# A four-layer sequence model rewritten from whole batches in lockstep to eight interleaved parts of 512 tokens

### Which function is being tuned?

```python
# layer 1: 256 inner channels, 16 states
u = silu(causal_conv4(x_in) + conv_b);  dt = softplus(dt_low @ W_dt + b_dt)
h = exp(dt * A[n]) * h + dt * u * B[t, n]        # for each channel and state, over all tokens
y[t] = sum_n h[n] * C[t, n] + u * D;             out = (y * silu(z)) @ W_out
# layer 2: 8 experts of 336, the best two of each token
w, sel = top_k(x @ router_w, 2);  w = softmax(w)
out += cw[:, e] * ((a * silu(g)) @ W2[e] + b2[e])   # a, g = split(x @ W1[e] + b1[e])
# layer 3: 16 heads of 8, phi = elu + 1
kv = decay_scan(phi(k) * v);  ks = decay_scan(phi(k))
o = phi(q) * kv / clip(sum_head(phi(q) * ks));   g = sigmoid(o @ Wgate.T + bgate)
out = (g * o + (1 - g) * v) @ Wout.T
# layer 4: 8 experts of 512, the best one, rank below 256
out = residual + weight * (gelu(dispatch @ wi[e]) @ wo[e])[top1, slot]
```

### What was edited?

The unit of work becomes a part of 512 tokens of one batch, 8 parts in all. A table of offsets places the stages of a part in time: every engine runs through 229 steps, and in each step does the work of every part whose offset falls there. The scans of part b hold 16 steps, one state and two channel halves each; its layer 2 begins some 29 steps after its first scan, its attention 65 and its dispatch 87 steps after. In the second part of a batch the scan begins from states kept of the first. C is no longer a scalar of a token: the states are multiplied by a C row that is broadcast over partitions, the products of one channel half by GpSimd and of the other by VectorE, and TensorE adds them up in PSUM by a product with the identity. ScalarE writes the decay into PSUM. The convolution becomes four products on TensorE. Layer 2 is computed for the two chosen experts alone: each token's row is scattered to DRAM twice by expert, in tiles of 80 rows of one expert, 20 tiles a part; a tile's weights are loaded by an expert number that is read from memory, its products are f32, the bias is added by a bf16 product, and the outputs are gathered from DRAM. Layers 3 and 4 compute the same as before, in parts of 512 tokens.

```diff
-    HALF = 512
...
+    H = 512
+    NT = H // P
+    PARTS = T // H
+    NB = BATCH * PARTS
...
+    TR = 80
+    NTL = (2 * H + E * (TR - 1)) // TR
...
+    SCAN0 = 15
+    D_F, D_E, D_C, D_G = 18, 29, 65, 87
+    PAIR0 = 10
+    PAIR_AT = [PAIR0 + p * 8 // 5 for p in range(NP)]
...
+        yacc = ps[:, 0:2, :]
+        dA = ps[:, 2:4, :]
...
+        def parts_at(t, begin):
+            return [(b, t - scan_at(b) - begin) for b in range(NB)]
...
+        def by_dve(n, h):
+            return h == 1
...
+            def load_weights(b, i):
...
+                e = sp.value_load(emap[0:1, b % 2, i:i + 1], min_val=0, max_val=E - 1)
+                sp.dma_start(w1_s[:, j % W1R, :], w1[bass.ds(e, 1)].rearrange("o h i -> (o h) i"))\
+                    .then_inc(w_loaded[j % W2R], 16)
+                sp.dma_start(w2_s[:, j % W2R, :, :], w2[bass.ds(e, 1)].rearrange("o (j p) d -> p (o j) d", p=IC))\
...
-        def pool_loop(pool, i, k):
...
-                for nn in range(2 if i is not None else 0):
...
-                    for h in range(NH):
-
-                        pool.wait_ge(scan_done, (i * E + e) * SCANS + 2 * nn + h + 1)
-                        if isinstance(e, int) and e == 0 and nn == 0:
-                            pool.wait_ge(dtu_ready, NH * i + h + 1)
-                        for b in range(NB):
-                            last = nc.gpsimd.tensor_tensor(
-                                bx[:, 2 * nn + h, b * HALF:(b + 1) * HALF], dtu[:, h, b * HALF:(b + 1) * HALF],
-                                b_rep[:, slot, b * HALF:(b + 1) * HALF], ALU.mult)
-                        last.then_inc(bx_ready, 1)
...
+            def inputs_of_scan(b, n):
...
+                for h in range(NH):
+                    g = unit(b, n, h)
+                    if g >= UR:
+                        pool.wait_ge(scan_done, g - UR + 1)
+                    G.tensor_tensor(bx[:, g % UR, :], dtu[:, b % 2, h, :], bc[:, m % BCR, 0, :], ALU.mult)\
...
+            def outputs_of_scan(b, n):
+                m = b * N + n
+                for h in range(NH):
+                    if by_dve(n, h):
+                        continue
+                    g = unit(b, n, h)
+                    pool.wait_ge(scan_done, g + 1)
+                    if g >= UR:
+                        pool.wait_ge(acc_done, g - UR + 1)
+                    G.tensor_tensor(hc[:, g % UR, :], hs[:, g % UR, :], bc[:, m % BCR, 1, :], ALU.mult)\
+                        .then_inc(hc_pool, 1)
...
+                    for c in range(2):
+                        G.indirect_dma_start(
+                            out=xs_dram[b % 2],
+                            out_offset=bass.IndirectOffsetOnAxis(ap=slot[:, b % 4, c, k:k + 1], axis=0),
+                            in_=xn_f[:, k, :], in_offset=None, bounds_check=NTL * TR - 1, oob_is_err=False)\
...
+                    for c in range(2):
+                        G.indirect_dma_start(
+                            out=got[:, c, k, :], out_offset=None, in_=ys_dram[b % 2],
+                            in_offset=bass.IndirectOffsetOnAxis(ap=slot[:, b % 4, c, k:k + 1], axis=0),
+                            bounds_check=NTL * TR - 1, oob_is_err=False).then_inc(gathered, 16)
...
+                for b, k in parts_at(t, -1):
+                    if 0 <= k < N:
+                        inputs_of_scan(b, k)
+                for b, k in parts_at(t, D_E):
+                    experts(b, k)
+                for b, k in parts_at(t, D_C):
+                    attention(b, k)
+                for b, k in parts_at(t, 1):
+                    if 0 <= k < N:
+                        outputs_of_scan(b, k)
+                for b, k in parts_at(t, D_G):
+                    dispatch(b, k)
...
-            def decays(new, ms):
...
-                    S.activation(dA[:, m, :], dt[:, h, :], ACT.Exp, scale=neg_a[:, h, bass.ds(e * 2 + nn, 1)])\
-                        .then_inc(exp_ready, 1)
...
+            def decays(b, n, h):
+                g = unit(b, n, h)
...
+                S.activation(dA[:, g % 2, :], dt[:, b % 2, h, :], ACT.Exp, scale=neg_a[:, h, n:n + 1])\
+                    .then_inc(exp_ready, 1)
...
-                for part in range(2):
-
-                    for n, (w, x_) in enumerate(((w1_lo, x1_hi), (w1_hi, x1_lo), (w1_hi, x1_hi))):
-                        last = mm(pm[0:IC, 2 * (c % 2) + part, :],
-                                  one_pass(w[:, ee, part * I + jj * IC:part * I + (jj + 1) * IC]),
-                                  one_pass(x_[:, tb * HALF:(tb + 1) * HALF]), start=(n == 0), stop=(n == 2))
...
-                    for tt in range(2):
-                        for h in range(NH):
-                            last = nc.tensor.transpose(
-                                pz[:, q % 2, tt * DI + h * P:tt * DI + (h + 1) * P],
-                                hs[:, 2 * nn + h, (2 * q + tt) * P:(2 * q + tt + 1) * P], ident)
-                    last.then_inc(hT_ready, 1)
...
+            def add_outputs(b, n):
...
+                    wait_hc(pe, g + 1)
+                    mm(yacc[:, h, :], ident, hc[:, g % UR, :], start=False, stop=(n == N - 1)).then_inc(acc_done, 1)
...
+            def gate_up(b, k):
...
+                    which = sel[:, b % 2, i:i + 1].to_broadcast([BK, TR])
+                    tokens = xgT[:, (b * (NTL // TG) + i // TG) % 2, i % TG * TR:(i % TG + 1) * TR]
+                    for part, bank in ((1, gate_of(j)), (0, up_of(j))):
+                        for jj in range(NJ):
+                            at = part * I + jj * IC
+                            o_ = bank[:, jj * TR:(jj + 1) * TR]
+                            mm(o_, w1_s[:, j % W1R, at:at + IC], tokens, start=True, stop=False)
+                            last = mm(o_, bias_s[:, at:at + IC], which, start=False, stop=True)
...
-            def scan(new, m):
...
-                V.tensor_tensor_scan(hs[:, m, :], dA[:, m, :], bx[:, m, :], 0.0, ALU.mult, ALU.add)\
-                    .then_inc(scan_done, 1)
...
-            def add_state(new, qs):
...
-                    for tt in range(2):
-                        t = 2 * q + tt
-                        last = V.scalar_tensor_tensor(
-                            out=acc[:, t, :], in0=pz[:, q % 2, tt * DI:(tt + 1) * DI],
-                            scalar=c_tok[:, t, bass.ds(e * 2 + nn, 1)], in1=acc[:, t, :],
-                            op0=ALU.mult, op1=ALU.add)
-                    last.then_inc(hT_used, 1)
...
+            def scan(b, n, h):
...
+                before = 0.0 if first_part(b) else carry[:, n, h:h + 1]
...
+                V.tensor_tensor_scan(hs[:, g % UR, :], dA[:, g % 2, :], bx[:, g % UR, :], before, ALU.mult, ALU.add)\
+                    .then_inc(scan_done, 1)
...
+            def outputs_of_scan(b, n):
...
+                    dve.wait_ge(scan_done, g + 1)
+                    if g >= UR:
+                        dve.wait_ge(acc_done, g - UR + 1)
+                    V.tensor_tensor(hc[:, g % UR, :], hs[:, g % UR, :], bc[:, (b * N + n) % BCR, 1, :], ALU.mult)\
+                        .then_inc(hc_dve, 1)
```

More of the change, by code:

```diff
@@ L210, in build_program @@
[L210 to L221, removed]
+        xn_ready = {n: sem(f"xn_ready_{n}") for n in LN if n != "moe_again"}
@@ L231, in build_program @@
         scan_done = sem("scan_done")
[L232 to L239, removed]
+        carried = sem("carried")
+        hc_dve = sem("hc_by_dve")
+        hc_pool = sem("hc_by_pool")
+        acc_done = sem("acc_done")
@@ new lines, in build_program @@
+        y3_ready = sem("y3_ready")
+        gap_ready = sem("gap_ready")
+        gexp_ready = sem("gap_exp_ready")
+        both_ready = sem("both_ready")
+        weights_ready = sem("token_weights_ready")
+        slot_ready = sem("slot_ready")
+        emap_ready = sem("emap_ready")
+        sel_ready = sem("sel_ready")
+        xs_scattered = [sem(f"xs_scattered{n}") for n in range(2)]
+        xg_loaded = [sem(f"xg_loaded{n}") for n in range(2)]
+        w_loaded = [sem(f"w_loaded{n}") for n in range(W2R)]
@@ new lines, in build_program, with side_bank, fill, filled @@
+        side_no = {f: n for n, f in enumerate(f for t in range(STEPS) for f in side_fills(t))}
+        def side_bank(name, b):
+            return ps[:, 6 + side_no[name, b] % 2, :]
+        def fill(pe, name, b):
+            n = side_no[name, b]
+            if n >= 2:
+                pe.wait_ge(side_read[n % 2], n // 2)
+            return side_bank(name, b)
+        def filled(eng, name, b):
+            n = side_no[name, b]
+            eng.wait_ge(side_filled[n % 2], n // 2 + 1)
+            return side_bank(name, b)
@@ new lines, in has_read, with after_read, tiles, first_part @@
+        def has_read(name, b):
+            return side_read[side_no[name, b] % 2]
+        def after_read(eng, name, b):
+            n = side_no[name, b]
+            eng.wait_ge(side_read[n % 2], n // 2 + 1)
+        def tiles(bank, w=D):
```

(170 more changed lines are left out.)

1744 lines of the change are left out of this document (791 added, 953 removed).

### What did one profiled run look like?

The page is one execution under the profiler, slowest core; times in us unless marked ns, Lnnn a source line. Parts: engine busy times, 40 slices in busy tenths (PEclk is TensorE's granted clock), DMA queues, the critical chain, the costliest instruction groups (busy, mean ns, idle before and its releaser), DMA issues.

```text
span 1302.6 us, 17070 instructions
## 1 busy us (share of the span) xinstructions
PE 945.6 (73%) x4876; PEld 717.8 (55%) x4876; DVE 1002.9 (77%) x2033; ACT 572.0 (44%) x670; POOL 729.5 (56%) x406
## 2 busy tenths in 40 slices
PE   2634445678989868888888586888887779995436
PEld 1223335346767753666776444677766457783326
DVE  3289998539999997699999994999999934447411
ACT  1532220366565614755655246565661342232332
POOL 3099992039998503599983031999882341111324
PEclk9655556769999977799999876899998679997569
DMA  3211110023131100231220003132213121100011
GB/s 127 66 55 59 62 51 1 0 83 93 54 96 54 42 1 3 81 97 52 93 85 12 1 0 99 49 97 64 80 40 110 37 68 38 32 16 0 23 52 53
DMA packets 49510, 69.18 MB, mean 53 GB/s; under 512 B 4893, under 2 KB 35086, under 8 KB 49328
## 3 DMA queue, kind: packets, MB, share of 16 engines
q1 hardware_dynamic: 47264, 64.44, 16.7%
q0 software_dynamic: 2192, 4.10, 0.9%
HBM read 62.07 MB, written 9.75 MB: 55 GB/s over the span
## 4 chain that ended last, share of the span: by engine, by line
PE 39%; DVE 31%; issue 13%; POOL 6%; ACT 3%; DVEq 2%; DMA 1%; ACTq 0%; POOLq 0%
PE pm L972 12%; DVE acc L1330 8%; PE pz L1003 7%; PE pw L987 7%; DVE big L1314 5%; POOL big L497 5%; DVE x L1358 2%; PE pw L799 2%; DVE act_s L1344 2%; PE pw L810 1%; PE pz L827 1%; ACT sg L744 1%; PE pm L799 1%; PE pm L946 1%; DVE chan L1131 1%
## 5 line engine op out<-in xcount | busy, mean ns | idle before, releaser
L497 POOL TENSOR_TENSOR big<-chan,b_rep 128x512 f32<-128x512 f32 x256 | 516.4, 2053 | 158.0 <-DVE chan L1144 88.7
L1314 DVE TENSOR_TENSOR_SCAN big<-big 128x1024 f32<-128x1024 f32 x128 | 332.9, 2601 | 16.5 <-POOL big L497 9.6
L1003 PE MATMUL pz<-consts_s,big 128*128 128x128 f32 x1024 | 183.2, 322 | 153.2 <-DVE big L1314 86.5
L1003 PEld LDWEIGHTS pz<-consts_s,big 128*128 128x128 f32 x1024 | 137.8, 163 | 202.8 <-DVE acc L1330 86.8
L1330 DVE SCALAR_TENSOR_TENSOR acc<-pz,c_tok,acc 128x256 f32<-128x256 f32 x512 | 213.7, 467 | 7.2 <-PE pz L1003 7.0
L744 ACT ACTIVATE sg<-pm,b_s 112x512 f32<-112x512 f32 x192 | 127.9, 687 | 196.0 <-PE pm L972 195.2
L972 PE MATMUL pm<-x_hi,w_lo 128*112 128x512 f32 x384 | 172.7, 450 | 31.9 <-DVE act_s L1344 17.9
L987 PE MATMUL pw<-w_s,act_s 112*128 112x128 f32 x1536 | 182.0, 275 | 2.0 <-DVE act_s L1344 2.0
L987 PEld LDWEIGHTS pw<-w_s,act_s 112*128 112x128 f32 x1536 | 179.2, 192 | 6.3 <-issue 2.6
L734 ACT ACTIVATE big<-chan,neg_a 128x1024 f32<-128x1024 f32 x128 | 141.6, 1143 | 93.4 <-DVE big L1314 91.7
L1344 DVE SCALAR_TENSOR_TENSOR act_s<-pm,b_s,sg 112x512 f32<-112x512 f32 x192 | 138.3, 739 | 50.6 <-ACT sg L744 50.6
(11 more groups left out here) (228 smaller groups left out, 1115.3 us busy)
## 6 DMA issues: line engine op xcount, KB each, us to landing
b_rep<-bT_scratch SPq DMA_DIRECT2D x64, 512.0 KB, 5.5
w_s<-in_w SPq DMA_DIRECT2D x33, 336.0 KB, 3.2
w_s<-in_w SPq DMA_DIRECT2D x32, 168.0 KB, 3.2
dispatch_scratch<-big POOLq DMA_DIRECT2D x1, 2064.0 KB, 9.2
big<-dispatch_scratch SPq DMA_DIRECT2D x8, 258.0 KB, 3.1
xt<-in_x SPq DMA_DIRECT2D x4, 512.0 KB, 6.1
x<-in_x SPq DMA_DIRECT2D x4, 512.0 KB, 4.9
out_y<-rows SPq DMA_DIRECT2D x4, 512.0 KB, 3.4
```

Of the source, the lines that this page charges most:

```text
L497: last = nc.gpsimd.tensor_tensor(bx[:, 2 * nn + h, b * HALF:(b + 1) * HALF], dtu[:, h, b * HALF:(b + 1) * HALF], b_rep[:, slot, b * HALF:( ...
L1003: last = nc.tensor.transpose(pz[:, q % 2, tt * DI + h * P:tt * DI + (h + 1) * P], hs[:, 2 * nn + h, (2 * q + tt) * P:(2 * q + tt + 1) * P] ...
L1314: V.tensor_tensor_scan(hs[:, m, :], dA[:, m, :], bx[:, m, :], 0.0, ALU.mult, ALU.add)\
```

### What were the times without the change?

| | before |
|---|---|
| median of 3 runs | 1302.38 us |
| profiled execution, its own time | 1305.36 us |
| its span in the profile | 1302.6 us |
| TensorE busy | 945.6 us (73%) |
| VectorE busy | 1002.9 us (77%) |
| GpSimd busy | 729.5 us (56%) |
| ScalarE busy | 572.0 us (44%) |
| chain that ended last | PE 39%, DVE 31%, issue 13%, POOL 6%, ACT 3% |

### What happened to the run time?

The kernel now needs 8.7% more time.

The kernel became slower: 1417.19 us (median of 4 runs, 1409.51 to 1422.17) against 1303.05 us, a ratio of 1.0874 with a 95% interval of 1.0821 to 1.0928. The profiled execution took 1416.76 us, its span is 1414.9 us.

A forecast was written before the change was run, and what follows sets the result against it. The prediction took GpSimd to bound the 128 scan steps: setup 80, scans 883, experts behind them 125 and the last part's serial stages 175 us, summing to 1263 us, between 1155 and 1390.

The forecast's parts named there:

- a step of the scan stretch: Scan stretch: three GpSimd products 5.55 us, one indirect transfer 1.15, attention's products 0.2, together 6.9 us a step.
- the 883 of the forecast: Scan stretch: 128 steps of 6.9 us, bound by GpSimd, 883 us.
- a forecast of 5.3: VectorE in a scan step: two scans of half of 2.6 us, one product of 0.7, some 2 for the rest.
- GpSimd's product: Scan steps: 1.85 us each, between 1.2 without VectorE's traffic and 2.05 before; three a step.
- The strongest way to slower: Scan steps: product stays at 2.2 us, indirect transfers wait, step 8.0 us, kernel 1400 us; slower overall had chance 0.39.
- The setup: Ahead of the scans: like the 65 us of before, in more and smaller steps, 80 us.
- The part behind the last scan: Pipeline drain: 125 us of experts plus 175 us of gather, attention, dispatch and last experts in series.
- 125 of the 300 us: Behind the scans: last two parts and a bit through the experts, about 2.7 us a tile, 20 tiles a part.

### Why was the prediction wrong?

**The main cause.** The rewritten kernel took 1417 us instead of 1303 mainly because the exponentials that each scan waits for (its decays) stood behind the experts' Silus in ScalarE's list, and these behind TensorE's products and their wait for VectorE. With the exponentials formed one step earlier, ahead of all Silus and the Tanh of that step, and nothing else changed, it took 1329.15 us: 88 of the 114 us of loss went with the order of one list, on the engine that was least busy (46%). VectorE's idle time before its scans until a decay came fell from 263 to 16 us; 97 us of it came back as waits of its gated products for a Silu. Part of the gain came through TensorE's clock: the same 5792 instructions kept TensorE busy for 1010.6 us instead of 1050.9, at a mean granted clock of 0.84 instead of 0.80.

**The step that failed.** The forecast made a step of the scan stretch as long as the work of its busiest engine, 6.9 us, named GpSimd as that engine, and put the waiting between the engines' lists at nothing. The 128 steps took 8.04 us on the mean. Naming GpSimd was wrong, but that is not what made the forecast too low: taken for each part of 16 steps, the busiest engine's work (GpSimd's in part 0, VectorE's in part 1, TensorE's from part 2 on) adds up to 828 us, less than the 883 of the forecast, and the stretch took 1029. In the 201 us between, the busiest engine of the part stood idle, because the engines' lists wait for each other. The other order of ScalarE's list alone shortened the stretch by 86 us.

**What was left out of the step.** The forecast never costed TensorE in the steps of the scan, though the change gives it two f32 products of 512 columns with the identity a step, and the convolution and the expert tiles. Measured in the fullest steps (the 32 of 613 to 935 us): TensorE busy for 7.8 us, VectorE 7.0 against a forecast of 5.3, GpSimd 5.5 against 6.9, and the step 10.1, which is 2.3 us more than TensorE's work. Leaving 193 us of TensorE's work out saved 92 us; leaving 226 us of ScalarE's out saved 44; giving GpSimd 128 further products, 164 us, which VectorE was spared, cost 29. That no engine's time goes one for one fits a chain that passes through all of them.

**GpSimd's product.** The forecast took 1.85 us, between 2.05 and 1.2, arguing that VectorE has gaps and reads its decay from PSUM. Right in direction, mis-sized: 1.43 and 1.30 us on the mean. The 2.05 us of before was itself a mean over short and long products, with 1.29 us in the median and 3.71 for the longest (ns: min/median/max):

```profile
L497 POOL TENSOR_TENSOR big<-chan,b_rep x256: 1256/1291/3711, 61.8 to 964.8; 128x512 f32<-128x512 f32 x128
```

What lengthens a product is an instruction of VectorE with two operands in SBUF beside it, and the scan now has one there instead of two. With half of the decays put back into SBUF, GpSimd's products rose to 1.52 and 1.55 us on the mean, and the scans concerned from 1.21 to 2.19 us in the median. The Trainium skill, "SBUF — State Buffer", section "Who interferes with whom", says that a VectorE instruction with at most one SBUF input, outside VectorE's 2-port performance modes, does not contend with GpSimd, and that one with two does contend with a GpSimd instruction that reads SBUF, as these products do; the trace agrees, 1.21 us against 2.19 us. With the products of state and C all on GpSimd, so that VectorE's own product of two SBUF operands was gone, GpSimd's took 1.28 us each. That the place of the decay accounts for the whole fall from 2.05 us was not tried.

**The rival that came out at the right time.** The strongest way to slower was forecast at 1400 us, by GpSimd's product staying at 2.2 us and a step of 8.0 us. Time and step were nearly met (8.04 us), by luck, since the mechanism was another: the product was 1.3 to 1.4 us, and even with all the products of state and C on GpSimd the kernel took only 1445.75 us, 29 more.

**The other terms.** The setup took 48 us for 80. The part behind the last scan took 339 us for 300, with TensorE busy for 237 of it; with the f32 gate and up products left out it still took 326 (one run). These products were a part of the count from which 125 of the 300 us had been derived, and they set little of it. What sets it was not tried.

**What stays open.** With ScalarE's order mended the kernel is still slower than before, by 1.5 to 2.5%, with 9.0 us a full step (144 us for 16) of which TensorE is busy for 120.7/16 = 7.5 and VectorE for 113.0/16 = 7.1. How much of that is the two engines' own work and how much further waiting in lists was not separated. Which order of all lists is best was not found: moving VectorE's gated products ahead of its scans saved 33 us in the first order of ScalarE's list and cost 15 in the second.

### What carries over to other kernels?

Where many stages are interleaved by a table of steps, do not take the length of a step from the busiest engine: write down, for each engine, what stands in its list ahead of the instruction that the next engine waits for, and follow that chain once round. What needs nothing of a waiting instruction should not stand behind it: here the decays of the next step, moved ahead of the Silus, were worth 88 us. The same idea on VectorE's list gained 33 us or lost 15, depending on ScalarE's, so measure each order with the others in place. And cost every engine that gets new work, not only the one under suspicion.

### What did the runs show of the hardware?

The memory in which an operand lies changed the time of the same instruction. A scan of 128x512 with its decay in PSUM took 1.21 us beside a busy GpSimd, with its decay in SBUF 2.19 us in the median and 4.6 at most; the shortest took 1.19 us there too, so it is a wait that some meet and others do not. VectorE's product with two SBUF inputs (L1148) took 0.67 us in the median and 5.5 us at most; one of the stretched ones in the timeline of the kernel after:

```profile
724.34 1.28 POOL L557 TENSOR_TENSOR ring<-ring 128x512 f32<-128x512 f32 x1
724.72 3.89 DVE L1148 TENSOR_TENSOR ring<-ring 128x512 f32<-128x512 f32 x1
725.57 2.49 POOL L545 TENSOR_TENSOR ring<-chan,ring 128x512 f32<-128x512 f32 x2
```

VectorE's 3.89 us span three products of GpSimd, not one: GpSimd's second and third, issued after VectorE's, ended before it (at 728.06 against 728.61). GpSimd's own first took 1.28 us and the two others 2.49 together, no longer than they take undisturbed. The Trainium skill, "SBUF — State Buffer", section "SBUF: two separate sides", says that whichever starts first holds the shared ports for its whole instruction; the trace agrees that VectorE waits instead of sharing, and adds that it can wait for several GpSimd instructions in a row.

A table load took ScalarE 1.283 us each of the 173 times, and the instruction behind it began at once: behind a load that started at 786.70 us and ended at 787.98, an exponential started at 788.00. The loads were 222 us of ScalarE's time, yet leaving nearly all of them out shortened the kernel by 44 us, and by 13 us with both lists in another order.

TensorE's gate and up products came at 0.27 us for each group of f32 and bf16 product at 701 to 705 us, where the granted clock was the full one (1.00, 2.4 GHz), and at 0.51 us at 779 to 785 us, where it was half (0.50, 1.2 GHz), as windows of the kernel after show (bounds, length, busy of PE, PEld, DVE, ACT, POOL, then PEclk, DMA share, GB/s):

```profile
701.00:705.00 4.00, 4.00 (x44) 3.70 (x42) 2.22 (x4) 1.47 (x4) 1.79 (x2) 1.00 0.93 279
779.00:785.00 6.00, 5.58 (x34) 5.61 (x34) 2.30 (x4) 1.65 (x2) 2.85 (x2) 0.50 0.01 3
```

Before the first stretch TensorE had been busy without a gap from 690 us on. Before the second it stood idle for 3.36 us, and the granted clock fell from 1.00 to 0.50 while it did, between 778 and 779 us. So in this step the chain that left TensorE waiting also made its next link longer.
